# Attention on eight cores: exponentials as the stationary operand of the value product

**Profiler page.** One profiled execution on the slowest core, in us unless ns is written; L12 is line 12 of the kernel. 1 busy time (PEld: TensorE's weight loads), 2 busy tenths in 40 slices (PEclk: granted clock), 3 DMA queues, 4 the chain that ended last, 5 costly groups with the idle time before them and its releaser, 6 DMA issues.

```text
span 3758.6 us, 53851 instructions; the slowest of 8 cores (3651.4 to 3758.6 us)
## 1 busy us (share of the span) xinstructions
PE 3243.2 (86%) x14240; PEld 1285.2 (34%) x14240; DVE 2270.0 (60%) x3064; ACT 1863.1 (50%) x3262; POOL 448.3 (12%) x413
## 2 busy tenths in 40 slices
PE   4888788886899999986878888888978999999998
PEld 2322233323344444433322222222233334344443
DVE  4575667774568564633787777777833657464441
ACT  3678655566335343322237777777863334242320
POOL 0211588890000000000000000000000000000000
PEclk9988998887899999997989999999999878888887
DMA  6554455564444445554000000000123334443534
GB/s 186 191 157 146 132 174 170 168 179 151 163 147 167 164 165 174 172 183 148 6 6 7 1 7 7 7 1 1 24 82 144 133 129 141 157 146 124 174 125 155
DMA packets 121786, 442.82 MB, mean 118 GB/s; under 512 B 15264, under 2 KB 15520, under 8 KB 121120
## 3 DMA queue, kind: packets, MB, share of 16 engines
q1 hardware_dynamic: 81808, 292.57, 23.0%
q0 software_dynamic: 39696, 146.82, 13.3%
HBM read 395.16 MB, written 58.72 MB: 121 GB/s over the span
## 4 chain that ended last, share of the span: by engine, by line
PE 62%; DVE 12%; issue 10%; ACT 8%; DMA 6%; POOL 1%; SPq 1%; DVEq 0%; ACTq 0%; POOLq 0%
PE PA L694 9%; PE PB L694 9%; PE PA L520 8%; PE PA L540 7%; PE PA L735 7%; PE PA L467 6%; PE PB L735 6%; PE PB L492 5%; DVE mx L1185 3%; ACT E L941 3%; PE PB L460 2%; PE PB L577 2%; ACT sil L990 1%; DMA win<-wg 1%; DMA betaT<-beta 1%
## 5 line engine op out<-in xcount | busy, mean ns | idle before, releaser
L941 ACT ACTIVATE E<-PA 128x512 bf16<-128x512 f32 (+3 forms) x1664 | 911.6, 570 | 415.1 <-PE PA L520 296.6
L1185 DVE TENSOR_REDUCE mx<-PB 128x2 f32<-128x1024 f32 (+3 forms) x780 | 884.4, 1156 | 258.2 <-PE PB L492 198.0
L540 PE MATMUL PA<-E,Vp 128*128 128x512 bf16 (+3 forms) x1664 | 652.4, 393 | 52.8 <-DVE QB L1160 21.2
L694 PE MATMUL PB<-xT,WGU 128*128 128x512 bf16 x2048 | 501.8, 412 | 24.0 <-DVE tgb L1397 14.4
L520 PE MATMUL PA<-QA,KA 65*128 65x512 bf16 (+1 forms) x832 | 337.3, 407 | 72.6 <-ACT E L941 65.8
L520 PE MATMUL PA<-QB,KB 128*128 128x512 bf16 (+1 forms) x832 | 314.3, 378 | 81.0 <-ACT E L941 77.4
L467 PE MATMUL PA<-actT,WQK 128*128 128x512 bf16 x1024 | 344.5, 404 | 36.7 <-DVE QB L1160 10.8
L492 PE MATMUL PB<-KA,QA 64*128 64x512 bf16 (+3 forms) x780 | 305.7, 392 | 24.9 <-DVE mx L1185 23.4
L694 PEld LDWEIGHTS PB<-xT,WGU 128*128 128x128 bf16 x2048 | 211.8, 104 | 311.5 <-issue 191.6
L994 ACT ACTIVATE hab<-H 128x512 f32<-128x512 f32 x256 | 161.3, 630 | 309.0 <-DVE H L1408 309.0
L492 PE MATMUL PB<-KB,QB 64*128 64x512 bf16 (+3 forms) x780 | 306.7, 393 | 0.0
(11 more groups left out here) (165 smaller groups left out, 3613.3 us busy)
## 6 DMA issues: line engine op xcount, KB each, us to landing
WGU<-wgu_t SPq DMA_DIRECT2D x254, 512.0 KB, 3.5
WD<-wd_t SPq DMA_DIRECT2D x128, 512.0 KB, 3.7
win<-wg POOLq DMA_DIRECT2D x64, 512.0 KB, 4.9
win<-wu POOLq DMA_DIRECT2D x64, 512.0 KB, 4.5
win<-wd POOLq DMA_DIRECT2D x64, 512.0 KB, 4.7
X<-x SPq DMA_DIRECT2D x8, 2048.0 KB, 11.8
wgu_t<-wtr POOLq DMA_DIRECT2D x64, 256.0 KB, 2.6
wd_t<-wtr POOLq DMA_DIRECT2D x32, 256.0 KB, 3.4
```

Source lines behind the costliest of these rows:

```text
L540: pe.matmul(OB[group % 2][:, c0:512], Vc[:, kt, c, 64 * hl:64 * hl + 128], E[t % 4][:, c0:512], start=(kt == 0), stop=last, skip_group_che ...
L694: mm = pe.matmul(GU[G % 2][:, b * 512:(b + 1) * 512], w[:, u * D + ic * 128:u * D + (ic + 1) * 128], xT_of(G)[:, ic * 512:(ic + 1) * 512], ...
L941: act.activation(E[t % 4][:, c0:512], SB[t % 2][:, c0:512], AF.Exp, scale=0.125).then_inc(S["exp"], 1)
L1185: dve.tensor_reduce(mx4[:, qt, :, ch], ps[:, :, 0:w], AXX, ALU.max).then_inc(S["aread"], 1)
```

**Starting point.**

- time, median of 3: 3678.4 us (3674.22 to 3686.1)
- span of the profiled execution, slowest core: 3758.6 us
- spans of cores 0 to 3 / 4 to 7, median: 3656.0 us / 3726.9 us
- mean granted TensorE clock, cores 0 to 3 / 4 to 7: 0.938 / 0.904
- busy: TensorE, VectorE, ScalarE, GpSimd: 3243.2, 2270.0, 1863.1, 448.3 us
- value matmuls (line 540): x1664, 652.4 us
- score matmuls (line 520): x832 and x832, 337.3 and 314.3 us
- exponentials (line 941): x1664, 911.6 us
- maxima (line 1185): x780, 884.4 us

**Reference program.**

```python
def _L0_attn_a_ref(x, gamma, beta, w_qkv):          # causal; 16 heads of 64
    qkv = jnp.einsum('bne,fe->bnf', xn, w_qkv)
    q, k, v = jnp.split(qkv, 3, axis=-1)
    q = to_heads(q) * d ** (-0.5)
    sim = jnp.einsum('bhqd,bhkd->bhqk', q, k)
    sim = jnp.where(causal_mask, neg, sim)
    attn = jax.nn.softmax(sim, axis=-1)
    out = jnp.einsum('bhqk,bhkd->bhqd', attn, v)
...
def _L0_attn_b_ref(x, w_qkv, w_proj, b_proj):       # full
    attn = jnp.einsum('bnhd,bmhd->bhnm', q * scale, k)
    attn = jax.nn.softmax(attn, axis=-1)
    out = jnp.einsum('bhnm,bmhd->bnhd', attn, v)
    return out @ w_proj.T + b_proj
...
x = x + _L0_attn_a_ref(_layernorm(x), gamma, beta, w_qkv_a)
x = x + _L0_ffn_ref(_layernorm(x), w_gate, w_up, w_down)
x = x + _L0_attn_b_ref(_layernorm(x), w_qkv_b, w_proj, b_proj)
x = x + _L0_ffn_ref(_layernorm(x), w_gate, w_up, w_down)
```

**Modification.** The exponentials become the weights: for each tile, four matmuls take 128 queries of E each as stationary operand and stream 64 columns of V and one of ones, so that the result has queries on its partitions, four blocks of 65 columns in one bank. The normalisation is a reciprocal of four columns and one multiplication on VectorE; the logarithm and the inverse are gone. The result is stored with tokens on partitions, so the causal attention adds it to the residual directly, and the full one turns it (eight 128x128 blocks a token tile) ahead of its projection. The bank that this frees makes three score banks; each is lent in turn to projections and turned blocks, after a plan made when the kernel is built. E has eight buffers instead of four, the first value of a group comes at least two tiles late and three after the last of the one before, with up to two values in an iteration to catch up. Evictions of the projections inside the loop go to ScalarE alone. Waits and PSUM tiles follow.

```diff
@@ -30,6 +30,8 @@
 NHT = INNER // 128
 NBLK = T // 512
 LN_EPS = 1e-5
+VW = 66
+NE = 8
 
 SEMS = (
     "bar", "const", "gb",
...
@@ -83,18 +85,70 @@
 
     tiles = last_tiles(causal)
     first = [i for i, (_, _, kt) in enumerate(tiles) if kt == 0] + [len(tiles)]
-    each = 8 if causal else 16
     due = [[] for _ in tiles]
     for qb in range(3):
-        i0, i1 = first[2 * qb + 2] + 5, first[2 * qb + 4] - 1
-        for i in range(i0, i1):
-            u, end = 4 * each * (i - i0) // (i1 - i0), 4 * each * (i - i0 + 1) // (i1 - i0)
-            while u < end:
-                tt, m = divmod(u, each)
-                k = min(each - m, end - u)
-                due[i].append((4 * qb + tt, m, m + k))
-                u += k
+        i0, i1 = first[2 * qb + 2], first[2 * qb + 4]
+        for j in range(4):
+            due[i0 + 3 + j * (i1 - i0 - 5) // 4].append(4 * qb + j)
     return due
+
+
+PROJECT_AT = ((4, 4), (5, 3), (6, 3), (7, 3), (8, 3))
+
+
+def loop_plan(causal):
+
+
+    nb = len(b_tiles(causal))
+    nt = NPAIR * nb
+    begin, free = {}, {}
+    mm, ev = p_due(causal)
+    for c in range(2, NPAIR):
+        for k in range(8):
+            its = [i for i in range(nb) for (k2, _, _) in mm[i] if k2 == k]
+            out = [i for i in range(nb) for (k2, _) in ev[i] if k2 == k]
+            begin[(c - 2) * nb + its[0]] = ("P", c, k)
+            free[(c - 2) * nb + out[-1] + 2] = ("P", c, k)
+    if not causal:
+        for i, due in enumerate(end_due(False)):
+            for tt in due:
+                for h in range(2):
+                    begin[(NPAIR - 1) * nb + i + 2 * h] = ("T", tt, h)
+                    free[(NPAIR - 1) * nb + i + 2 * h + 2] = ("T", tt, h)
+    bank = {("S", u): u for u in range(3)}
+    scores, nxt = [[] for _ in range(nt)], 3
+    for t in range(nt):
+        if t in begin:
+            bank[begin[t]] = bank["S", t]
+        elif nxt < nt:
+            bank["S", nxt] = bank["S", t]
+            scores[t].append((nxt, ("S", t)))
+            nxt += 1
+        if t in free and nxt < nt:
+            bank["S", nxt] = bank[free[t]]
+            scores[t].append((nxt, free[t]))
+            nxt += 1
+    return bank, scores, {v: k for k, v in begin.items()}
+
+
+def value_due(causal):
+
+
+    tiles, ends = b_tiles(causal), last_tiles(causal)
+    kts = [kt for c in range(NPAIR) for (_, _, kt) in (tiles if c + 1 < NPAIR else ends)]
+    out, norm, v, soonest = [[] for _ in kts], {}, 0, 0
+    for t in range(len(kts)):
+        while v <= t and len(out[t]) < 2:
+            if kts[v] == 0:
+                if t < max(v + 2, soonest):
+                    break
+            out[t].append(v)
+            v += 1
+            if v < len(kts) and kts[v] == 0:
+                norm[t + 1] = v
+                soonest = t + 3
+    out[-1] += range(v, len(kts))
+    return out, norm
...
-            for ic in range(NIC):
-                mm[16 * k + 6 + ic].append((k, ic, 1))
+            for i in range(4):
+                mm[16 * k + 5 + i].append((k, 2 * i, 2))
             for h in range(2):
-                ev[16 * k + 14 + h].append((k, h))
+                ev[16 * k + 11 + h].append((k, h))
...
-    Vp = sb("Vp", [128, NTT * NPAIR * 192], BF16, at=P0)
-    OT = sb("OT", [128, NPAIR * T], BF16)
+    Vp = sb("Vp", [128, NTT * H * VW], BF16, at=P0)
+    OTB = [sb("OTB%d" % i, [128, D], BF16) for i in range(2)]
+    assert cur[0] <= P0 + 48 * 1024
+    OQ = sb("OQ", [128, NTT * D], BF16, at=P0 + 48 * 1024)
...
-    E = [sb("E%d" % i, [128, 512], BF16) for i in range(4)]
-    lnd = sb("lnd", [128, 512], F32)
-    rec = [sb("rec%d" % i, [128, 512], F32) for i in range(2)]
+    E = [sb("E%d" % i, [128, 512], BF16) for i in range(NE)]
...
-    SB = (PA[:, 0:512], PA[:, 512:1024])
+    RB = (PA[:, 0:512], PA[:, 512:1024], PA[:, 1024:1536])
+    OV = PA[:, 1536:1808].rearrange("p (j d) -> p j d", j=4)
     OB = (PA[:, 1024:1536], PA[:, 1536:2048])
     AB = (PB[:, 0:1024].rearrange("p (h k) -> p h k", h=2),
           PB[:, 1024:2048].rearrange("p (h k) -> p h k", h=2))
-    V4 = Vp[:, :].rearrange("p (t c z d) -> p t c z d", t=NTT, c=NPAIR, z=3)
-    Vc = Vp[:, :].rearrange("p (t c z) -> p t c z", t=NTT, c=NPAIR)
-    OTp = OT[:, :].rearrange("p (c t) -> p c t", c=NPAIR)
+    V4 = Vp[:, :].rearrange("p (t h d) -> p t h d", t=NTT, h=H)
+    O3 = OQ[:, :].rearrange("p (t d) -> p t d", t=NTT)
...
-                def score(t):
+                def score(t, before):
                     c, i = divmod(t, nb)
                     hl, qb, kt = (tiles if c + 1 < NPAIR else ends)[i]
                     c0 = first_col(qb, kt)
                     if i == 0 and c < 3:
                         pe.wait_ge(S["pads"], 12 * f + 4 * (c + 1))
-                    if t == 0:
-
-                        pe.wait_ge(S["aread"], n.now("slot"))
                     if kt == 0:
                         pe.wait_ge(S["qm%d" % qb], 32 * (rep + c + 1))
-                    if t >= 2:
-                        pe.wait_ge(S["exp"], exp0 + t - 1)
+                    if before is None:
+
+                        pe.wait_ge(S["aread"], n.now("slot"))
+                        taken(f, 14)
+                    elif before[0] == "S":
+                        pe.wait_ge(S["exp"], exp0 + before[1] + 1)
+                    elif before[0] == "P":
+                        taken(f, 8 * before[1] + before[2])
+                    else:
+                        pe.wait_ge(S["otEv"], 2 * before[1] + before[2] + 1)
                     q, k = QK[c % 3][hl], QK[c % 3][2 + hl]
                     edge = causal and kt >= 4 * qb
                     rows = 65 if hl == 0 else 128
-                    mm = pe.matmul(SB[t % 2][:, c0:512], k[0:rows, kt * 128:(kt + 1) * 128],
+                    to = RB[bank_of["S", t]]
+                    mm = pe.matmul(to[:, c0:512], k[0:rows, kt * 128:(kt + 1) * 128],
                                    q[0:rows, qb * 512 + c0:qb * 512 + 512],
                                    start=True, stop=not edge, skip_group_check=True)
                     if edge:
-                        mm = pe.matmul(SB[t % 2][:, c0:c0 + 128], ident[:, :], diagk[:, :],
+                        mm = pe.matmul(to[:, c0:c0 + 128], ident[:, :], diagk[:, :],
                                        start=False, stop=True, skip_group_check=True)
                     mm.then_inc(S["sB"], 1)
 
-                def value(t, group):
+                def value(t):
                     c, i = divmod(t, nb)
                     hl, qb, kt = (tiles if c + 1 < NPAIR else ends)[i]
-                    c0 = first_col(qb, kt)
                     pe.wait_ge(S["exp"], exp0 + t + 1)
                     if kt == 0:
-                        if group >= 2:
-                            pe.wait_ge(S["norm"], norm0 + group - 1)
-                        taken(n.now("burst") - 1)
-                        if group < 2:
-                            taken(n.now("burst") - 2)
+                        g = n.now("group")
+                        n.up("group")
+                        if g:
+                            pe.wait_ge(S["norm"], norm0 + g)
+                        else:
+                            taken(f, 15)
+                    j0 = first_col(qb, kt) // 128
                     last = kt == (4 * qb + 3 if causal else NTT - 1)
-                    pe.matmul(OB[group % 2][:, c0:512], Vc[:, kt, c, 64 * hl:64 * hl + 128],
-                              E[t % 4][:, c0:512], start=(kt == 0), stop=last,
-                              skip_group_check=True).then_inc(S["pv"], 1)
+                    for j in range(j0, 4):
+                        mm = pe.matmul(OV[:, j, 0:65], E[t % NE][:, j * 128:(j + 1) * 128],
+                                       V4[:, kt, 2 * c + hl, 0:65], start=(kt == 0 and j == 0),
+                                       stop=last, skip_group_check=True)
+                    mm.then_inc(S["pv"], 1)
+
+                def turn_heads(tt, h):
+
+                    if tt % 4 == 0 and h == 0:
+                        pe.wait_ge(S["norm"], norm0 + 8 * NPAIR - 6 + tt // 2)
+                    if tt < 12:
+                        t = began["T", tt, h]
+                        pe.wait_ge(S["exp"], exp0 + t + 1)
+                        to = RB[bank_of["T", tt, h]]
...
+                def project(tt, m0, m1):
+
+                    ps = (tt % 2) * 1024 if tt >= 12 else 0
+                    if m0 == 0:
+                        pe.wait_ge(S["otEv"], 2 * tt + 2)
+                        if tt == 0:
+                            pe.wait_ge(S["aread"], n.now("slot"))
+                            pe.wait_ge(S["wprj"], 16)
+                        else:
+                            pe.wait_ge(S["prX"], tt - 1 if tt > 12 else tt)
+                        if tt == 12:
+                            pe.wait_ge(S["fsb"], 4 * f + 1)
+                    for m in range(m0, m1):
+                        nn, ic = divmod(m, NIC)
```

(184 more changed lines are left out.)

102 lines of the change are left out of this document (51 added, 51 removed).

**Estimate beforehand.** The prediction took TensorE to bound both attention stages. Savings of 48 and 26 us (value matmuls) and 37 and 25 us (waits), against costs of 20 and 8 us, gave 108 us saved: 3570 us, between 3480 and 3660.

**After the run.** The kernel now needs 3.0% less time.

The changed kernel takes 0.9699 of the time of the kernel before (95% interval 0.9672 to 0.9725): about 3568 us against 3678.4 us, 110 us less.

A forecast was written before the change was run, and what follows sets the result against it.

The forecast's parts named there:

- Four matmuls of 65 columns at 42 ns each: Value product, both attentions: pitch between 30 and 56 ns, taken as 42, so 168 ns replace 215; saves 48 and 26 us.
- The third bank and the late values: Both attentions: third score bank and late values recover two thirds of waits for exponentials, some 37 us full, 25 us causal.
- The dropped turns help too: Causal attention: no longer turning OT helps recover waits, counted within the 25 us there, without a size of its own.
- One value bank costs perhaps 20 us: Value product: one bank in place of two makes each of 128 groups wait for its normalisation, perhaps 20 us in all.
- The turned heads of the last pair cost 8 us: Last pair: turning its heads adds 8 us, counted against the saving.
- Logarithms and inverses leave ScalarE: Normalisation: logarithms and inverses leave ScalarE, which isn't the bound; no saving was given for it.
- 854 ns a tile in the full attention: Full attention, 1905 to 2780 us, 1024 tiles: TensorE busy 767 of 875 us, about 854 ns a tile.
- The counter-case: Value product: 80 ns matmuls cost 165 us, the single value bank eats the score banks' saving; 3780 us; slower: 0.14.

**Why the prediction came true, and where its terms did not.**

The prediction was 3570 us and the change gave about 3568, a ratio of 0.9699. The time was right by luck in part. The largest term, 74 us for shorter value matmuls, was worth 10 to 17 us, and parts that the prediction priced low or not at all made up for it, the third score bank above all. Below, "by the stages" means the time from the first to the last exponential of each attention, as the median over the cores of one execution.

**What made the gain.** In the main not TensorE columns. With the changed kernel streaming 128 columns of V in place of 65, so that the value product cost the old price, the time was still 0.9727 of the kernel before (0.9677 to 0.9778): 100 of the 110 us stayed. With the value's stream halved in the kernel before and nothing else changed that costs time, it was the same, 1.0016 (0.9988 to 1.0044). The largest part that was shown is the third score bank. With scores kept to two banks, and the third left to projections and turned heads, the changed kernel took 0.9856 (0.9802 to 0.991), so the bank is worth 58 us; with 128 columns it is worth 28 us by the ratios (0.9804 to 0.9727, with intervals that overlap) and 41 us by the stages. The second part is the result with tokens on partitions, which needs no joins in the causal attention (the matmuls that turn finished heads before VectorE adds them to the residual): the kernel before without them took 0.9927 (0.9872 to 0.9981), 27 us less, of which 13 us are seen in the causal attention and 18 in its last pair. With only two score banks and 128 columns the changed kernel keeps a ratio of 0.9804 (0.9678 to 0.993), 73 us below the kernel before, or 53 us by the stages. Less the joins, some 35 to 46 us aren't assigned: the bank of its own for projections, the vanished logarithms and inverses, and the late values are all in there, and weren't run apart. Moving the evictions of projections to ScalarE isn't a gain by itself: in the kernel before it cost 70 us (1.019). Four buffers for exponentials instead of eight showed nothing in the stage times of the kernel with two banks and 128 columns.

**"Four matmuls of 65 columns at 42 ns each save 48 us in the full attention and 26 in the causal one."** The step that was mis-sized, twice. The pitch was 30 ns, the lower bound, so a tile paid 120 ns in place of 215 and the saving on paper was 97 us in the full attention and some 52 in the causal one. The worth was about 10 us in all (0.9727 against 0.9699, with intervals that overlap; 17 us by the stages). The low clock and gaps between matmuls took the rest, and the prediction had a term for neither. In the full attention the granted clock is 0.967 before, 0.918 after, 0.978 with 128 columns and 0.877 where the kernel before streams half. Its two levels are 2.4 and 1.2 GHz, so a stage that lasts T at a mean clock c loses (1 - c) T at most, and less where TensorE waits anyway. The starts of the matmuls tell more. The table puts each matmul at what it takes at 2.4 GHz (columns divided by 2.4, and 2.5 ns, as the spacings of 30, 56 and 215 ns for 65, 128 and 512 columns show); what the spacing grew by at the lower clock stands under the clock, and all other time under gaps. These are estimates from the starts on every core, medians, so that a line adds up within 2 us.

| full attention, us | stage | columns at 2.4 GHz | lost to the clock | gaps |
|---|---|---|---|---|
| kernel before | 954.8 | 762 | 25 | 168 |
| before, half of the value's columns | 961.0 | 659 | 96 | 206 |
| before, evictions on ScalarE | 1008.8 | 762 | 70 | 179 |
| changed, two score banks, 128 columns | 938.7 | 773 | 21 | 145 |
| changed, two score banks, 65 columns | 938.7 | 666 | 82 | 190 |
| changed, three score banks, 128 columns | 917.4 | 773 | 16 | 128 |
| changed kernel | 894.3 | 666 | 56 | 172 |

Halving the stream in the kernel before saved 102 us and lost 71 to the clock and 39 to gaps. From 128 to 65 columns with three banks, 107 us were saved, 40 went to the clock and 44 to gaps, and 23 were seen; with two banks nothing was. In the causal attention, at 0.896 against 0.801, the same working has 57 us saved, 43 lost to the clock and 17 to gaps, and 128 columns were 6 us faster there. The last two pairs of lines each differ only in the length of the stream, and the clock differs on all eight cores (0.975 to 0.979 with three banks and 128 columns, 0.882 to 0.947 with 65), so there the lower clock follows from the change of the stream. It isn't the only thing that lowers it: with the evictions on ScalarE no matmul changed, and 44 of the 54 us lost in the full attention are clock.

The Trainium skill's page "TensorE: Matmul & The Clock Gate", in its Part 1, says that the throttled state is the default and that activity releases it. The traces agree in direction: with half of the value's columns left out the granted clock went from 0.967 to 0.877.

The same page, under "Wait — 56ns, not 53.3ns?", has a fixed cost of about 2.5 ns on top of the columns at 2.4 GHz, which as an estimate gives 56 ns for 128 columns and 30 ns for 65. The traces agree with both. Its section on the back-to-back issue gap also names about 81 ns for sustained matmuls of 128 columns with their weight loads; here four and eight in a row repeat every 56 ns at the high clock, and that measurement decides.

**"The third bank and the late values recover two thirds of the waits for exponentials, 37 and 25 us."** The direction was right, the reading of the row was not, and the 25 us are only a third of the 77 us that the causal attention waits. On core 3 these waits (scores and values together) went from 68.7 to 59.8 us in the full attention and from 77.1 to 94.5 us in the causal one. With two banks and 65 columns they are 81.1 us and 107.9. A bank is worth what it keeps away, and that can't be read from the wait before. At the high clock and 128 columns a third bank cut the wait of the scores by 14.7 us in the full attention (59.6 to 44.9), and the wait for the normalisation grew by as much (18.1 to 32.9); in the causal one it cut 32.9 us (95.8 to 62.9), of which 17 came back at the values and 8 at the normalisation. The rows of waits therefore don't add up to the 21 us that the full attention gained; the table has 16 us of it in gaps and 5 in the clock. At 65 columns the bank gave 44 us there, 26 of them clock.

**"The dropped turns help too."** Named and put in with 25 us of waits, but it is a term of its own, 13 to 27 us. The rows for it were in the trace: VectorE waits 35.1 us for the turned blocks in the last causal pair, in strict order ahead of work that TensorE and ScalarE need. Without the joins that pair took 75.5 us in place of 93.9.

**"One value bank costs perhaps 20 us."** TensorE waits 42 us for the normalisation on core 3 (29.7 in the full attention and 12.6 in the causal one). With the first value of each group one tile later that wait fell from 29.7 to 10.3 us and the time by some 14 us, in two executions each. But the old waits of values and projections for casts and for normalised results, about 75 us in both stages, are gone in the changed kernel, which the prediction left out.

**"The turned heads of the last pair cost 8 us."** Not run apart. From the last exponential of the full attention to the end the changed kernel takes 796.6 us against 788.3, which fits the term.

**"Logarithms and inverses leave ScalarE, which isn't the bound."** Not run apart; it is one of the parts of the unassigned 35 to 46 us.

**"854 ns a tile in the full attention."** The window from 1905 to 2780 us ends before the stage does: on that core its exponentials run to 2872 us, and with 955 us for 1024 tiles a tile takes about 930 ns. The sum didn't use the figure.

**The counter-case**, short matmuls at 80 ns because weight loads don't hide: ruled out by 30 ns measured.

**What to carry to other kernels.**

Before counting TensorE columns as saved time, look at the granted clock of the stage: where TensorE has gaps, halve the stream in a throw-away copy and see whether the time moves at all. Here it moved by nothing with two score banks and by 23 of 107 us with three. Ask of a wait for another engine not how long it is, but how many results TensorE may run ahead of it: the wait for exponentials was 68 us before and 58 us after in the full attention, though the added bank was worth 28 to 58 us of the whole. Moving evictions to the engine that makes what TensorE waits for cost 1.9% alone; whether it costs anything in the changed kernel, with three score banks, wasn't run.

**What the runs showed of the hardware.**

- 65-column matmuls, each with a 128-column weight load of its own, repeat every 30 ns at 2.4 GHz; at 128 columns it is 56 ns. A weight load itself lasts about 97 ns in the trace, so the loads overlap the matmuls.
- The granted clock of a stretch changed with the program around it. With half of the value's columns left out in the kernel before, it went from 0.967 to 0.877 in the full attention and from 0.876 to 0.789 in the causal one; with 128 columns for 65 in the changed kernel it rose from 0.918 to 0.978 and from 0.801 to 0.896; with the projections' evictions moved from VectorE to ScalarE, and no matmul changed, it fell from 0.967 to 0.918.
- The low clock lay almost wholly in the first head of each pair: 0.938 and 0.996 in the first and second heads of the full attention before, 0.776 and 0.996 with half of the value's columns, 0.843 and 0.988 in the changed kernel. No run asked why.
- A shorter stream can be slower: with two score banks the causal attention took 714.6 us with 65 columns and 704.0 us with 128.
